# Dividing by the softmax sums ahead of the transposes, on GpSimd, in a cross attention of sixteen heads

**Trace summary.** How to read it: one execution, slowest core, us unless ns; L and a number is a source line. 1 busy time by engine, 2 the same in 40 slices (tenths; PEclk the granted TensorE clock), 3 DMA queues, 4 the chain that set the end, 5 groups by cost and what they waited for, 6 DMA issues and landing times.

```text
span 222.5 us, 5059 instructions; the slowest of 8 cores (219.4 to 222.5 us)
## 1 busy us (share of the span) xinstructions
PE 211.8 (95%) x2101; PEld 176.9 (79%) x2101; DVE 133.5 (60%) x322; ACT 115.7 (52%) x269; POOL 9.3 (4%) x20
## 2 busy tenths in 40 slices
PE   6699799999999999999989999999999999999993
PEld 6596678776988798786769888876798988898882
DVE  3339999578523258857654326644647875677651
ACT  3116788433305460032416167656299966697640
POOL 6000033000000000000200000000000000000000
PEclk9999999999999999999999888888888888888888
DMA  6999999743206654559999965000139999200000
GB/s 153 305 340 323 277 362 346 253 141 145 96 0 239 217 211 144 189 209 295 295 342 355 358 233 190 3 0 0 40 153 253 309 327 336 105 0 3 0 0 21
DMA packets 7301, 42.08 MB, mean 189 GB/s; under 512 B 936, under 2 KB 1536, under 8 KB 2928
## 3 DMA queue, kind: packets, MB, share of 16 engines
q1 hardware_dynamic: 6992, 41.30, 56.1%
q10 hardware_dynamic: 288, 0.48, 0.8%
HBM read 41.66 MB, written 0.11 MB: 188 GB/s over the span
## 4 chain that ended last, share of the span: by engine, by line
PE 84%; DVE 9%; DMA 3%; issue 1%; ACT 0%; SPq 0%; DVEq 0%
PE bank L186 57%; PE bank L1236 8%; PE bank L1237 4%; DMA ring<-w_qk 3%; PE bank L1156 3%; PE bank L188 3%; PE bank L190 3%; PE bank L189 3%; DVE kz L555 2%; PE bank L891 2%; DVE cT L548 1%; DVE split L524 1%; PE bank L849 1%; DVE X L665 1%; PE bank L951 1%
## 5 line engine op out<-in xcount | busy, mean ns | idle before, releaser
L186 PE MATMUL bank<-xT,ring 128*64 128x112 f32 x1008 | 58.3, 280 | 2.2 <-DMA ring<-w_qk 2.0
L186 PEld LDWEIGHTS bank<-xT,ring 128*64 128x64 f32 x1008 | 55.2, 150 | 5.7 <-issue 2.8
L1236 PE MATMUL bank<-split,qz 128*112 128x512 f32 x64 | 26.2, 444 | 0.0
L1237 PE MATMUL bank<-split,hl 128*112 128x256 f32 x64 | 19.3, 302 | 0.0
L469 ACT ACTIVATE hT<-bank,cb_sb 128x112 f32<-128x112 f32 x64 | 17.2, 349 | 0.6 <-PE bank L186 0.5
L186 PE MATMUL bank<-ring,hT 128*64 128x256 f32 (+2 forms) x120 | 17.0, 389 | 0.1
L798 DVE TENSOR_TENSOR hl<-hT,qz 128x448 fp32r<-128x448 f32 x16 | 10.0, 625 | 11.6 <-ACT qz L475 11.6
L1236 PEld LDWEIGHTS bank<-split,qz 128*112 128x112 f32 x64 | 12.8, 201 | 4.5 <-DVE split L791 0.7
L891 PE MATMUL bank<-ident 128*128 128x128 f32 x84 | 13.6, 318 | 1.6 <-POOL ident L232 1.6
L891 PEld LDWEIGHTS bank<-ident 128*128 128x128 f32 x84 | 12.4, 228 | 2.8 <-POOL ident L232 1.6
L756 DVE CUSTOM_DVE_ANT_0 p<-bank,mask_sb 112x375 f32<-112x375 f32 x16 | 8.7, 547 | 8.7 <-PE bank L186 8.5
(11 more groups left out here) (220 smaller groups left out, 356.3 us busy)
## 6 DMA issues: line engine op xcount, KB each, us to landing
ring<-w_e SPq DMA_DIRECT2D x10, 1024.0 KB, 8.2
late<-w_e SPq DMA_DIRECT2D x6, 1024.0 KB, 13.1
ring<-w_gu SPq DMA_DIRECT2D x4, 1024.0 KB, 6.9
ring<-w_f SPq DMA_DIRECT2D x3, 1024.0 KB, 6.6
ring<-w_wq SPq DMA_DIRECT2D x2, 1024.0 KB, 12.4
ring<-w_w SPq DMA_DIRECT2D x2, 1024.0 KB, 16.5
ring<-w_dn SPq DMA_DIRECT2D x4, 512.0 KB, 5.2
ring<-w_qk SPq DMA_DIRECT2D x2, 512.0 KB, 8.0
```

Of the source, the lines that this page charges most:

```text
L186: return nc.tensor.matmul(o, left, right, start=start, stop=stop)
L1236: nc.tensor.matmul(at[0:T, :].rearrange("p (w d) -> p w d", w=2), hh[:, e % 2, f, :], both, start=f == 0, stop=False)
L1237: ins = nc.tensor.matmul(at[0:T, D:2 * D], hl[:, e % 2, f, :], both[:, 0, :], start=False, stop=f == FT - 1)
```

**Timings so far.**

| | value |
|---|---|
| median of 2 runs | 224.1 us (223.96 to 224.25) |
| the profiled execution's own time | 224.27 us |
| its span, slowest core (all cores 219.4 to 222.5) | 222.5 us |
| TensorE busy, whole span | 211.8 us (95%) |
| VectorE busy | 133.5 us (60%) |
| ScalarE busy | 115.7 us (52%) |
| GpSimd busy | 9.3 us (4%) |
| stretch 130 to 148 us: TensorE / VectorE / ScalarE / GpSimd | 18.00 / 10.68 / 12.13 / 0.00 us |
| stretch 148 to 152 us: TensorE / VectorE / ScalarE / GpSimd | 3.29 / 1.12 / 0.77 / 0.00 us |
| granted TensorE clock in both stretches | 0.81 |

**Computes.**

```python
scale = DIM_HEAD ** (-0.5)
xn = layer_norm(x, ln_g, ln_b)
cn = layer_norm(context, cln_g, cln_b)
q = (xn @ Wq).reshape(b, n, HEADS, DIM_HEAD).transpose(0, 2, 1, 3) * scale
k, v = jnp.split(cn @ Wkv, 2, axis=-1)
sim = jnp.einsum('bhid,bjd->bhij', q, k) + mask[:, None, :, :]
attn = jax.nn.softmax(sim, axis=-1)
out = jnp.einsum('bhij,bjd->bhid', attn, v)
out = out.transpose(0, 2, 1, 3).reshape(b, n, INNER) @ Wout
h = xn @ W1
val, gate = jnp.split(h, 2, axis=-1)
out = out + jax.nn.silu(gate) * val @ W2
```

**Patch.** GpSimd now multiplies each head's exponentials by the reciprocal of their sum, between the exponential and the transposes, in place in `p1`. VectorE takes the reciprocals two heads at a time (`e_lengths`) where it took eight. The spreads, their copies and the multiplication on the way out are gone; ScalarE copies the product out plainly, two head pairs' worth at a time, in four pieces (`e_keep_o`). `p1` holds six heads where it held four, TensorE issues the scores four heads ahead where it was three, and ScalarE's exponentials run three ahead where they ran two. After the last transposes TensorE does the first quarter of the output projection before the last product with the values.

```diff
+P1S = 6
-        p1, p1T = sb("p1", [T, 4, S2]), sb("p1T", [CP, 8, CH, T])
-        rb = sb("rb", [P, 2, 4, T])
+        p1, p1T = sb("p1", [T, P1S, S2]), sb("p1T", [CP, 8, CH, T])
...
+                for h in range(H):
+                    pool.wait_ge(s("e_recip"), h // 2 + 1)
+                    nc.gpsimd.tensor_scalar(p1[:, h % P1S], p1[:, h % P1S], rs[:, h:h + 1], None, ALU.mult).then_inc(s("e_norm"), 1)
...
-                def e_keep_sums(n):
-                    act.wait_ge(s("e_spread"), n + 1)
-                    A(rb[:, n], ps[7][:, 0:4 * T].rearrange("p (a b) -> p a b", b=T), ACT.Copy).then_inc(s("e_rb"), 1)
...
+                def e_keep_o(n):
+                    act.wait_ge(s("e_mixed"), n + 1)
+                    A(oT[:, 2 * n:2 * n + 2, :], ps[5 + n // 2][:, n % 2 * 2 * T:(n % 2 + 1) * 2 * T].rearrange("p (a b) -> p a b", b=T), ACT.Copy).then_inc(s("e_oT"), 1)
+
+                for h in range(3):
+                    e_exp(h)
                 for h in range(H):
-                    if h + 2 < H:
-                        e_exp(h + 2)
+                    if h + 3 < H:
+                        e_exp(h + 3)
                     if h % 2 == 0:
                         act.wait_ge(s("e_turned"), h + 1)
                         A(p1T[:, h % 8], ps[3 + h % 2][0:CP, 0:CH * T].rearrange("p (c i) -> p c i", i=T), ACT.Copy).then_inc(s("e_pT_a"), 1)
-                    if h == 11:
-                        e_keep_sums(0)
-                e_keep_sums(1)
+                    if h in (7, 11, 15):
+                        e_keep_o(h // 4 - 1)
+                e_keep_o(3)
...
-                    if h >= 4:
-                        dve.wait_ge(s("e_turned"), h - 3)
+                    if h >= P1S:
+                        dve.wait_ge(s("e_turned"), h - P1S + 1)
...
-                def e_sums(n):
-                    dve.wait_ge(s("e_exp"), 8 * n + 8)
-                    V.reciprocal(rs[:, 8 * n:8 * n + 8], rs[:, 8 * n:8 * n + 8]).then_inc(s("e_recip"), 1)
-
-                def e_keep_o(n):
-                    dve.wait_ge(s("e_mixed"), n + 1)
-                    dve.wait_ge(s("e_rb"), n + 1)
-                    V.tensor_tensor(oT[:, 4 * n:4 * n + 4, :], ps[5 + n][:, 0:4 * T].rearrange("p (a b) -> p a b", b=T), rb[:, n], ALU.mult).then_inc(s("e_oT"), 1)
+                def e_lengths(n):
+                    dve.wait_ge(s("e_exp"), 2 * n + 2)
+                    V.reciprocal(rs[:, 2 * n:2 * n + 2], rs[:, 2 * n:2 * n + 2]).then_inc(s("e_recip"), 1)
...
                 e_shift(2)
+                e_lengths(0)
+                e_shift(3)
                 for h in range(H):
-                    if h + 3 < H:
-                        e_shift(h + 3)
+                    if h + 4 < H:
+                        e_shift(h + 4)
+                    if h % 2 == 0 and h + 2 < H:
+                        e_lengths(h // 2 + 1)
                     if h % 2:
                         dve.wait_ge(s("e_turned"), h + 1)
                         V.tensor_copy(p1T[:, h % 8], ps[3 + h % 2][0:CP, 0:CH * T].rearrange("p (c i) -> p c i", i=T)).then_inc(s("e_pT_d"), 1)
...
                 def e_turn(h):
-                    pe.wait_ge(s("e_exp"), h + 1)
+                    pe.wait_ge(s("e_norm"), h + 1)
...
                 def e_mix(hp):
                     for half, kept in enumerate(("e_pT_a", "e_pT_d")):
                         pe.wait_ge(s(kept), hp + 2)
+                    if hp % 4 == 2:
+                        pe.wait_ge(s("e_oT"), hp // 2)
...
-                    if hp % 4 == 2:
-                        ins.then_inc(s("e_mixed"), 1)
-
-                def e_spread(n):
-                    pe.wait_ge(s("e_recip"), n + 1)
-                    if n:
-                        pe.wait_ge(s("e_rb"), n)
-                    for j in range(8):
-                        h, half = 8 * n + j, j % 2
-                        ins = mm(ps[7][half * DH:(half + 1) * DH, (j // 2) * T:(j // 2 + 1) * T], rs[:, h:h + 1].to_broadcast([T, DH]), ident[0:T, 0:T], True, True)
-                    ins.then_inc(s("e_spread"), 1)
+                    ins.then_inc(s("e_mixed"), 1)
...
-                    if n == 1:
-                        e_score(2)
+                    if n in (1, 2):
+                        e_score(n + 1)
                 ins.then_inc(s("e_w2"), 1)
                 for h in range(H):
-                    if h + 3 < H:
-                        e_score(h + 3)
+                    if h + 4 < H:
+                        e_score(h + 4)
                     e_turn(h)
                     if h % 4 == 1 and h > 4:
                         e_mix(h // 2 - 2)
-                    if h == 11:
-                        e_spread(0)
-                e_spread(1)
+                pe.wait_ge(s("e_oT"), 2)
+                by_tokens_on_halves(2, oT, "wo1", False, True, range(2))
                 e_mix(HP - 2)
-                pe.wait_ge(s("e_oT"), 1)
-                by_tokens_on_halves(2, oT, "wo1", False, True, range(4))
                 on_halves(2, 0, ident[0:T, 0:T], X[:, :], False, False)
-                pe.wait_ge(s("e_oT"), 2)
-                by_tokens_on_halves(2, oT, "wo1", False, True, range(4, 8)).then_inc(s("e_y"), 1)
+                by_tokens_on_halves(2, oT, "wo1", False, True, range(2, 4))
+                pe.wait_ge(s("e_oT"), 3)
+                by_tokens_on_halves(2, oT, "wo1", False, True, range(4, 6))
+                pe.wait_ge(s("e_oT"), 4)
+                by_tokens_on_halves(2, oT, "wo1", False, True, range(6, 8)).then_inc(s("e_y"), 1)
```

More of the change, by code:

```diff
@@ L422, in e_exp @@
                     act.wait_ge(s("e_shifted"), h + 1)
-                    A(p1[:, h % 4], p1[:, h % 4], ACT.Exp, bias=mx[:, h:h + 1], scale=-1.0, accum_out=rs[:, h:h + 1]).then_inc(s("e_exp"), 1)
-                def e_keep_sums(n):
-                    act.wait_ge(s("e_spread"), n + 1)
-                    A(rb[:, n], ps[7][:, 0:4 * T].rearrange("p (a b) -> p a b", b=T), ACT.Copy).then_inc(s("e_rb"), 1)
-                e_exp(0)
-                e_exp(1)
+                    A(p1[:, h % P1S], p1[:, h % P1S], ACT.Exp, bias=mx[:, h:h + 1], scale=-1.0, accum_out=rs[:, h:h + 1]).then_inc(s("e_exp"), 1)
+                def e_keep_o(n):
[3 more added lines that the diff above has]
+                    e_exp(h)
                 for h in range(H):
-                    if h + 2 < H:
-                        e_exp(h + 2)
+                    if h + 3 < H:
+                        e_exp(h + 3)
                     if h % 2 == 0:
@@ L753, in e_shift @@
                     dve.wait_ge(s("e_scores"), h + 1)
-                    if h >= 4:
-                        dve.wait_ge(s("e_turned"), h - 3)
-                    V.tensor_tensor_reduce(out=p1[:, h % 4], in0=ps[h % 2][0:T, 0:S2], in1=mask[:, :], scale=-1.0, scalar=3.0e38,
+                    if h >= P1S:
+                        dve.wait_ge(s("e_turned"), h - P1S + 1)
+                    V.tensor_tensor_reduce(out=p1[:, h % P1S], in0=ps[h % 2][0:T, 0:S2], in1=mask[:, :], scale=-1.0, scalar=3.0e38,
                                            op0=ALU.add, op1=ALU.min, accum_out=mx[:, h:h + 1]).then_inc(s("e_shifted"), 1)
-                def e_sums(n):
-                    dve.wait_ge(s("e_exp"), 8 * n + 8)
-                    V.reciprocal(rs[:, 8 * n:8 * n + 8], rs[:, 8 * n:8 * n + 8]).then_inc(s("e_recip"), 1)
-                def e_keep_o(n):
-                    dve.wait_ge(s("e_mixed"), n + 1)
-                    dve.wait_ge(s("e_rb"), n + 1)
-                    V.tensor_tensor(oT[:, 4 * n:4 * n + 4, :], ps[5 + n][:, 0:4 * T].rearrange("p (a b) -> p a b", b=T), rb[:, n], ALU.mult).then_inc(s("e_oT"), 1)
+                def e_lengths(n):
+                    dve.wait_ge(s("e_exp"), 2 * n + 2)
+                    V.reciprocal(rs[:, 2 * n:2 * n + 2], rs[:, 2 * n:2 * n + 2]).then_inc(s("e_recip"), 1)
                 for f in range(3):
@@ L779, in _ @@
                         V.tensor_copy(p1T[:, h % 8], ps[3 + h % 2][0:CP, 0:CH * T].rearrange("p (c i) -> p c i", i=T)).then_inc(s("e_pT_d"), 1)
[L780 to L785, removed]
                 def f_w_lo(e):
@@ L1155, in e_turn @@
                     for m in range(CH):
-                        ins = nc.tensor.transpose(ps[3 + h % 2][0:CP, m * T:(m + 1) * T], p1[:, h % 4, m * CP:(m + 1) * CP], ident[0:T, 0:T])
+                        ins = nc.tensor.transpose(ps[3 + h % 2][0:CP, m * T:(m + 1) * T], p1[:, h % P1S, m * CP:(m + 1) * CP], ident[0:T, 0:T])
                     ins.then_inc(s("e_turned"), 1)
```

**Estimate beforehand.** TensorE was taken to bound the head loop. Removing 3.0 us and adding 1.2 to 2.4 us of waits gave a net gain of 0.6 to 1.8 us, likeliest 1.2: 222.9 us, range 221.3 to 224.9 us.

**After the run.** Change in run time: +2.2%.

The kernel after takes 228.59 us (median of 11 runs, 227.31 to 230.13) beside 223.95 us before (10 runs, 223.15 to 224.64). The ratio is 1.0219 with a 95% interval of 1.0189 to 1.0249: slower by 4.6 us, where 1.2 us faster was forecast.

A forecast was written before the change was run, and what follows sets the result against it.

The forecast's parts named there:

- That TensorE alone sets the time in the loop: Loop of the heads: TensorE is busy throughout, 0.77 us a head, so cheaper VectorE or ScalarE work gives nothing.
- 3.0 us off TensorE's path: Removing both spreads saves about 1.3 and 1.0 us, plus 0.7 us of TensorE idling ahead of the second.
- The price of GpSimd's multiplication: In the head loop, one input of 375 columns takes 0.55 to 0.8 us, just keeping up with TensorE's 0.77.
- Waits of 0.3 to 0.6 us at about four pairs: Where no product with the values intervenes, TensorE waits on score, shift, reciprocal and GpSimd: 1.2 to 2.4 us.
- The strongest way to a slower kernel: GpSimd paces loop stretches without products, costing 5 us against 3 gained: 226 us; slower by over 2% given 0.03.

**Why the forecast of 1.2 us faster was wrong.**

The main cause of the 4.6 us is the length of GpSimd's multiplication: 1236 ns a head, where TensorE needs 0.77 us between one head's transposes and the next, so that TensorE waits for GpSimd at eight of the sixteen heads. It is shown by changing that length alone (the first row of the table also leaves out the wait for it), read as the stretch from the first exponential's table load to the next gate's product, on cores whose clock kept 0.81:

| one multiplication | stretch | over the kernel without it |
|---|---|---|
| left out | 31.1 us | |
| 125 of 375 columns, 602 ns | 31.7 us | 0.6 us |
| all columns, reciprocal broadcast as a second tensor, 812 ns | 32.5 us | 1.4 us |
| as in the kernel after, 1236 ns | 35.9 us | 4.8 us |

The measured 4.6 us add up, in microseconds: 3.0 removed with the spreads and the wait behind the last copy, 0.6 for a copy out of the transposes' bank that stands behind a shift, 4.8 for GpSimd, 1.0 for a late norm, 1.2 for a fall of the clock on the core that ends last. (The 4.8, 1.0 and 1.2 are differences of measured stretches, the 0.6 is read from one chain, and the 3.0 is what then remains of the 1.4 us by which the kernel without the multiplication is under the kernel before; it has a reading of its own below.)

**That TensorE alone sets the time in the loop, and that only its work and waits count.** Right for the kernel before, where it was busy for 18.00 of 18 us. In the kernel after, 9.8 us of the chain in the loop are GpSimd's; with the multiplication left out, the loop is again all TensorE's but for one wait of 0.6 us.

**3.0 us off TensorE's path.** Right in size. From the end of the last transposes to the end of the projection it was 7.9 us before and 6.2 us after, 1.7 us less, which is the second spread (1.0) and the wait ahead of it (0.7); the first spread, 1.3 us of the chain before, is gone from the loop.

**The price of GpSimd's multiplication, estimated at 0.55 to 0.8 us.** This is the step that failed. It was read from a product of two tensors (932 ns for 448 columns) and a copy (396 ns for 256 columns), with one input taken to cost no more than two. But the change's instruction multiplies a tensor by one scalar a partition, and no row of the kernel before had that form. It took 1236 ns, 2.5 ns a column by the run with 125 columns, and the two-tensor form of the very same product took 812 ns. The Trainium skill, "GPSIMD Engine Reference", section 4.1, calls work with one input "roughly line-rate" and that with two about twice as slow as on VectorE; here the measurement decides, and it is the other way round between these two forms. The Trainium skill, "GPSIMD Engine Reference", section 1, also tells of an interface to SBUF that GpSimd shares with VectorE. No run here shows it at work: the sixteen multiplications took 1233 to 1241 ns whether VectorE was busy or idle.

**Waits of 0.3 to 0.6 us at about four pairs, 1.2 to 2.4 us in all.** The mechanism is there, and at the length that the forecast assumed its size is right or a little high: 1.4 us at 812 ns, 0.6 us at 602 ns. At 1236 ns this is no longer the main term, and it does not add to the length but runs into it. The chain has GpSimd's multiplications back to back, four (4.88 us) and then twice two (2.46 us each). Ahead of each of the last two, it comes from TensorE's late scores through shift and reciprocal, while GpSimd idles 1.19 us, and only the three products with the values inside the loop let GpSimd catch up.

**The strongest way to a slower kernel: 1.1 us a head, 226 us.** The right rival, but 226 us lies outside the stated range, which ended at 224.9, and slower by over 2%, which is what came, was given 0.03. It was undervalued for the same reason, the missing price. Its cost of 5 us for GpSimd is near the 4.8 measured, partly by luck, since it was worked out for 1.1 us a head and a head took 1.24. The 2.6 us by which it was short are the costs that stood in no branch of the forecast: 0.6 for the copy behind a shift, 1.0 for the late norm and 1.2 for the clock, less 0.2.

**What the forecast left out: the norm behind the stage.** The last copy of the product moved from VectorE to ScalarE, ahead of a table load (1.28 us) and of copies that VectorE's subtractions wait for. VectorE works off its list in order, so the norm's statistics started 1.29 us behind the projection instead of 0.12. With that one copy put on VectorE the kernel took 227.6 us, and the stretch was 1.0 us shorter. The forecast followed TensorE's list to the end of the projection and did not look at what the other two engines had in front of their next task.

**What it left out besides: the granted clock.** The kernel before keeps 0.81 on all eight cores from 140 to 176 us. After the change five cores fall to 0.50 (1.2 GHz) for some 3 us, on the slowest core right behind 2 us in which TensorE was busy for 0.25 and 0.45 of the time, and a core with the fall needed 37.2 us for the stretch (from the first exponential's table load to the gate's product) instead of 35.9. The other three ran the same code through without one. The Trainium skill, "TensorE: Matmul & The Clock Gate", section "What's actually happening", says that the gate follows how busy the array has been and that its timing is not tied to the kernel's start, so that the same kernel meets it at different points. That only five of eight cores fell, and not at the same moment (148 to 151 us), agrees with it. In the profiled executions a fall in the loop shows on 10 of 16 cores with the multiplication of 1236 ns and on none of 30 cores at the same level with a shorter one or none. Behind the norm it shows on 13 of 30 cores where the norm is late and TensorE waits 0.7 us for it, and on none of 16 where it is not. With the multiplication left out, falls of 1.3 us behind the norm took back more than half of the 1.4 us gained: the time was 223.2 us, 0.6 us under the kernel before. So the falls come and go with the edits; that TensorE's idle time is the cause is the likeliest reading and stays open, as no run changed that alone.

**What to carry to other kernels.**

A row prices an instruction only in its own form. Before an engine is put as a link into a loop that another engine paces, take its price from the very form, at the very width, and compare that with the pace; if no row has the form, the slow branch deserves a chance that says so, and not 0.03. A gain inside a stage also has to be followed past its end: see which list the moved work now stands in, and what stands behind it there. And where a kernel keeps TensorE always busy, the first idle time may cost more than itself: here the falls of the clock, 1.2 to 1.3 us each, appeared only in kernels in which TensorE had come to wait.

**What the runs showed of the hardware.**

On GpSimd, multiplying 112 partitions of 375 float32 columns by a scalar a partition took 1236 ns, and 812 ns with the scalar broadcast as a second tensor; 125 columns of the first form took 602 ns. The first kept to 1233 to 1241 ns while TensorE's granted clock went from 0.81 to 0.50 and VectorE was busy or idle; the second took 812 ns at a granted clock of 0.81 and at 1.00 alike. A fall of the granted clock from 0.81 to 0.50 for some 3 us cost a core 1.2 us inside the loop (37.2 us instead of 35.9) and 1.3 us behind the norm (63.4 us instead of 62.1).
